# Self-attention: transposing the probabilities on VectorE in 32x32 squares with one quarter moved by DMA, and value products moved to the end of the step into other banks

**Profile.** The page is one execution under the profiler, slowest core; times in us unless marked ns, Lnnn a source line. Parts: engine busy times, 40 slices in busy tenths (PEclk is TensorE's granted clock), DMA queues, the critical chain, the costliest instruction groups (busy, mean ns, idle before and its releaser), DMA issues.

```text
span 1224.1 us, 33014 instructions
## 1 busy us (share of the span) xinstructions
PE 1203.3 (98%) x12420; PEld 958.1 (78%) x12420; DVE 753.1 (62%) x1813; ACT 639.7 (52%) x1260; POOL 586.2 (48%) x316
## 2 busy tenths in 40 slices
PE   7999999999999999999999999999999999999998
PEld 6877777777777777777777777889989987888786
DVE  4256756666666666765675664567666698637513
ACT  6456656566566656655665656643333347334231
POOL 6922433524425334243252359266656663564561
PEclk9999999999999999999999999999999999999999
DMA  7145555455555555555545542100000002232231
GB/s 285 36 135 135 152 141 154 124 139 149 130 142 138 133 146 135 130 148 138 149 125 139 154 124 79 62 2 2 2 3 2 19 21 86 92 99 86 91 133 69
DMA packets 85396, 129.43 MB, mean 106 GB/s; under 512 B 19536, under 2 KB 23888, under 8 KB 85328
## 3 DMA queue, kind: packets, MB, share of 16 engines
q1 hardware_dynamic: 79136, 119.81, 34.6%
q10 hardware_dynamic: 6192, 8.66, 2.9%
HBM read 61.28 MB, written 4.19 MB: 53 GB/s over the span
## 4 chain that ended last, share of the span: by engine, by line
PE 94%; DVE 3%; ACT 1%; issue 1%; DMA 0%; POOL 0%; POOLq 0%; SPq 0%; DVEq 0%
PE psum L218 43%; PE psum L2137 7%; PE psum L1784 7%; PE psum L1127 7%; PE psum L236 5%; PE psum L247 5%; PE psum L292 4%; PE psum L1116 3%; PE psum L1147 3%; PE psum L874 3%; PE psum L1166 1%; PE psum L1158 1%; PE psum L1176 1%; PE psum L278 1%; PE psum L1140 1%
## 5 line engine op out<-in xcount | busy, mean ns | idle before, releaser
L417 DVE CUSTOM_DVE_ANT_0 prob<-psum,mbias 128x512 f32<-128x512 f32 x256 | 165.4, 684 | 202.7 <-PE psum L236 202.7
L335 ACT ACTIVATE prob<-prob,nmx 128x512 f32<-128x512 f32 x256 | 182.6, 714 | 102.1 <-DVE nmx L417 69.7
L341 ACT ACTIVATE prob<-prob,rinv 128x512 f32<-128x512 f32 x256 | 176.2, 711 | 0.0
L440 DVE STREAM_TRANSPOSE blocks<-prob 128x512 f32<-128x512 f32 x240 | 163.1, 699 | 12.5 <-ACT prob L341 12.5
L595 POOL TENSOR_SCALAR ctx_a<-ctx_r 128x1536 fp32r<-128x1536 f32 x16 | 65.5, 4093 | 212.8 <-DMA ctx_r<-in_ctx 192.5
L366 ACT ACTIVATE V<-psum 128x512 f32<-128x512 f32 x120 | 71.7, 598 | 166.2 <-PE psum L218 166.2
L595 POOL TENSOR_SCALAR ctx_b<-ctx_r 128x1536 fp32r<-128x1536 f32 x16 | 65.5, 4092 | 190.6 <-PE psum L218 162.6
L218 PE MATMUL psum<-ctx_b,wk_h 128*128 128x512 f32 x384 | 127.3, 398 | 0.0
L218 PE MATMUL psum<-ctx_a,wk_h 128*128 128x512 f32 x384 | 126.8, 398 | 0.0
L218 PE MATMUL psum<-wv_h,ctx_b 128*128 128x512 f32 x384 | 124.8, 391 | 0.2 <-DVE K L432 0.2
L218 PE MATMUL psum<-wv_h,ctx_a 128*128 128x512 f32 x384 | 124.2, 390 | 0.2 <-DVE K L432 0.2
(11 more groups left out here) (242 smaller groups left out, 2821.7 us busy)
## 6 DMA issues: line engine op xcount, KB each, us to landing
turned<-blocks SPq DMA_DIRECT2D x840, 64.0 KB
ctx_r<-in_ctx SPq DMA_DIRECT2D x32, 768.0 KB
w_r<-in_L_ffn_W SPq DMA_DIRECT2D x64, 256.0 KB, 2.8
turned<-blocks ACTq DMA_DIRECT2D x120, 64.0 KB
xres<-in_x SPq DMA_DIRECT2D x16, 256.0 KB, 2.7
out<-tok SPq DMA_DIRECT2D x13, 256.0 KB, 3.6
tok<-in_x SPq DMA_DIRECT2D x3, 1024.0 KB, 11.9
mask<-in_mask_BxS_bf SPq DMA_DIRECT2D x32, 64.0 KB
```

The costliest lines, as they stand in the source:

```text
L335: act.activation(prob[:, r, :], prob[:, r, :], ACT.Exp, bias=nmx[:, r:r + 1], scale=-1.0, accum_out=rsum[:, r:r + 1]).then_inc(s_ex, 1)
L341: act.activation(prob[:, r, :], prob[:, r, :], ACT.Copy, scale=rinv[:, r:r + 1]).then_inc(s_pn, 1)
L417: dve.tensor_tensor_reduce(prob[:, r, :], S_bank[r], mbias[:, b, :], 1.0, 3.0e38, ALU.add, ALU.min, nmx[:, r:r + 1]).then_inc(s_mx, 1)
L440: dve.transpose(blocks[q % 2][:, :, r, :, :].rearrange("p g k n -> p k g n"), prob[:, r, :].rearrange("p (k g n) -> p k g n", g=4, n=HD)). ...
```

**Starting point.**

| | before |
|---|---|
| median of the timed runs | 1226.73 us |
| the profiled execution's own time | 1225.86 us |
| its span in the trace | 1224.1 us |
| TensorE matmul busy | 1203.3 us (98%) |
| VectorE busy | 753.1 us (62%) |
| ScalarE busy | 639.7 us (52%) |
| GpSimd busy | 586.2 us (48%) |
| chain that ended last | PE 94%, DVE 3%, ACT 1%, issue 1% |
| granted TensorE clock, mean | 0.998 |

**Reference program.**

```
def _L0_attn_ref(x, wq, wk, wv, wo):
    q = einsum('bsd,de->bse', x, wq) -> (heads, b, s, 32);  k, v likewise
    q = _rope(q, THETA);  k = _rope(k, THETA)
    scores = einsum('hbqd,hbkd->hbqk', q, k) * scale
    causal = tril(ones((s, s)))
    scores = where(causal, scores, -inf)
    attn = softmax(scores, axis=-1)
    o = einsum('hbqk,hbkd->hbqd', attn, v)
    return einsum('bsd,de->bse', o, wo)

x = x + _L0_xattn_ref(_layernorm(x), ctx_768, mask, Wq, Wk, Wv, Wo)
x = x + _L0_attn_ref(_layernorm(x), wq, wk, wv, wo)
x = x + _L0_ffn_ref(_layernorm(x), w_router, W1, b1, W2, b2)
```

**Modification.** For the first 13 of the 16 tiles (`TURNED = G - 3`) the scores are written with the batch of the query on the upper or lower half of the partitions. VectorE transposes the normalized probabilities in 32x32 squares with two instructions: the second half of the keys goes straight to `pX[:, 1]`, the first half to `squares`. Four DMAs of 64 KB on SyncE's queue move `squares` onto the lower half of each batch's partitions in `pX`. The square of early queries and late keys is masked by causality, and `pX` has zeros there from one memset. ScalarE's copies of the transposed probabilities fall away for these tiles. The value products of tile t-1 now stand last in TensorE's step, the transposed inputs go to bank 0, the value projection to bank 3, and VectorE's `dve_o` stands first in its step. The last three tiles keep the TensorE transposes.

```
@@ TensorE
+        TURNED = G - 3
+        def scores_by_batch(pe, ph):
+            pair, e = ph // 2 % 2, ph % 2
+            for n in range(DT):
+                for b in range(BPG):
+                    q = slice(b * SQ, (b + 1) * SQ)
+                    for r in range(4):
+                        ins = pe.matmul(bank[4 + r][q, n * SQ:(n + 1) * SQ],
+                                        q_T[pair][head_rows(r), n, e, q], k_T[pair][head_rows(r), n, e, q],
+                                        start=True, stop=True, tile_position=(r * HD, b * SQ))
+            return ins
+        def exchanged_values(pe, t, buf):
+            pe.wait_ge(s3_pX, 64 * t + 64)
+            settle(pe)
+            for n in range(DT):
+                for r in range(4):
+                    for b in range(BPG):
+                        rows, h = slice(b * SQ, (b + 1) * SQ), n * P + r * HD
+                        ins = pe.matmul(bank[b][head_rows(r), n * SQ:(n + 1) * SQ], v_s[rows, buf, h:h + HD],
+                                        pX[rows, :, r * DT + n, :], start=True, stop=True,
+                                        tile_position=(b * SQ, r * HD))
+            ins.then_inc(s3_PV, 1)
@@ def pe3(pe, t, ph):
             if units(t):
...
+                pe.wait_ge(s3_v, t + 1)
                 project_pair(pe, bank[3], pair, w_h, w_l, (2,))
-            if has(t - 1):
-                pe.wait_ge(s3_pn, t)
+            if has(t + 4):
                 at_least(pe, s3_od, t - 1)
-                pe.wait_ge(s3_v, t + 1)
-                for h in range(2):
-                    probabilities(pe, nxt, h).then_inc(s3_PT, 1)
+                pe_x(pe, t + 4, bank[0])
             if units(t):
                 project_pair(pe, bank[3], pair, w_h, w_l, (3,)).then_inc(s3_K, 1)
-            if has(t) and not scores_sooner:
+            if not scores_sooner:
...
-                scores(pe, ph).then_inc(s3_S, 1)
-            if has(t - 1):
-                pe.wait_ge(s3_pa, 2 * t)
-                settle(pe)
-                values(pe, nxt).then_inc(s3_PV, 1)
+                if isinstance(t, int) and t >= TURNED:
+                    scores(pe, ph).then_inc(s3_S, 1)
+                else:
+                    scores_by_batch(pe, ph).then_inc(s3_S, 1)
             if has(t - 2):
...
                 output_projection(pe, par).then_inc(s3_Wo, 1)
-            if isinstance(t, int) and t == 0:
-                pe.wait_ge(s3_v, 1)
-                project_values(pe, bank[1], 1).then_inc(s3_V, 1)
-            if has(t + 4):
-                pe.wait_ge(s3_rk, 2 * t + 6)
-                pe_x(pe, t + 4, bank[3])
-            if has(t + 1) and not (isinstance(t, int) and t == 0):
-                at_least(pe, s3_od, t)
-                pe.wait_ge(s3_v, t + 1)
-                project_values(pe, bank[1], ph + 1).then_inc(s3_V, 1)
+            pe.wait_ge(s3_rk, min(2 * t + 6, 2 * G) if isinstance(t, int) else 2 * t + 6)
+            project_values(pe, bank[3], ph + 1).then_inc(s3_V, 1)
+            if has(t - 1):
+                pe.wait_ge(s3_v, t)
+                at_least(pe, s3_od, t - 1)
+                if has(t + 4):
+                    pe.wait_ge(s3_xl, t + 5)
+                exchanged_values(pe, t - 1, nxt)
@@ def act3(act, t, ph):
+            if has(t - 2):
+                at_least(act, s3_Wo, t - 3)
+                act.wait_ge(s3_PV, t - 1)
+                src, high, _ = o_block(par)
+                copy(high, src).then_inc(s3_oa, 1)
...
-            if has(t - 1):
-                at_least(act, s3_PV, t - 1)
+            if isinstance(t, int) and t == G - 2:
+                act.wait_ge(s3_PV, t - 1)
                 for h in range(2):
-                    act.wait_ge(s3_PT, 2 * t - 1 + h)
+                    act.wait_ge(s3_PT, 2 * (t - 1 - TURNED) + 1 + h)
                     copy(p_place(h), bank[h]).then_inc(s3_pa, 1)
@@ VectorE
+        def dve_squares(dve, t, par):
+            by_block = sm[:, par].rearrange("p r l b (j k) -> p (r l b) j k", j=2)
+            dve.wait_ge(s3_pn, t + 1)
+            settle(dve)
+            at_least(dve, s3_PV, t)
+            for j, place in ((0, squares[:]), (1, pX[:, 1])):
+                dve.transpose(place, by_block[:, :, j, :]).then_inc(s3_sq, 1)
@@ def dve3(dve, t, ph):
+            if has(t - 2):
+                dve_o(dve, t - 2, par)
             if units(t):
                 rotate_low(dve, t)
...
+            if has(t - 1):
+                dve_squares(dve, t - 1, 1 - par)
...
+            if has(t + 4):
+                dve_x(dve, t + 4, ph, bank[0])
             if units(t):
                 rotate_high(dve, t)
             if not scores_sooner:
                 dve_masked(dve, t, par)
-            outputs_first = isinstance(t, int) and t in (1, 2, G - 4, G - 3)
-            if outputs_first:
-                dve_o(dve, t - 1, 1 - par)
-            if not scores_sooner:
                 dve_max3(dve, t, par)
-            if has(t - 1) and not outputs_first:
-                dve_o(dve, t - 1, 1 - par)
...
-            if has(t + 4):
-                dve_x(dve, t + 4, ph, bank[3])
@@ SyncE
-                sp.wait_ge(s3_XT, G)
-                load(sp, 0, 0, 0)
+                sp.wait_ge(s3_zero, 1)
+                for t in range(TURNED):
+                    sp.wait_ge(s3_sq, 2 * t + 2)
+                    for b in range(BPG):
+                        for i in range(2):
+                            sp.dma_start(pX[b * SQ:b * SQ + HD, i].rearrange("p u k -> p (u k)"),
+                                         squares[b * SQ + i * HD:b * SQ + (i + 1) * HD].rearrange("p u k -> p (u k)"))\
+                                .then_inc(s3_pX, 16)
+                    if t == TURNED - 2:
+                        sp.wait_ge(s3_XT, G)
+                        load(sp, 0, 0, 0)
```

More of the change, by code:

```diff
@@ L1088, in perceiver_layer @@
         r_cos, r_sin = (r_cos0, r_cos1), (r_sin0, r_sin1)
+        turned_at = m.at
         pT = m("pT", [P, 2, 4, 2, SQ], F32)
+        pX = Map(nc, turned_at)("pX", [P, 2, HEADS, HD], F32)
+        squares = m("squares", [P, HEADS, HD], F32)
+        assert m.at <= wo_at - 16 * 1024
         m = Map(nc, wo_at - 16 * 1024)
@@ L1103, in perceiver_layer @@
         s3_PT, s3_pa = sem("p3_PT"), sem("p3_pa")
+        s3_zero, s3_sq, s3_pX = sem("p3_zero"), sem("p3_squares"), sem("p3_pX")
         s3_PV, s3_oa, s3_od, s3_Wo, s3_x = sem("p3_PV"), sem("p3_oa"), sem("p3_od"), sem("p3_Wo"), sem("p3_x")
@@ L1205, in pe_before_last @@
             scores(pe, ph + 1).then_inc(s3_S, 1)
-            pe.wait_ge(s3_pa, 2 * t)
+            pe.wait_ge(s3_pa, 2 * (t - TURNED))
             values(pe, nxt).then_inc(s3_PV, 1)
@@ L1300, in act3 @@
                 at_least(act, s3_PV, t - 1)
-                copy(v_s[:, par, :], bank[1]).then_inc(s3_v, 1)
+                copy(v_s[:, par, :], bank[1 if isinstance(t, int) and t == 0 else 3]).then_inc(s3_v, 1)
+            if has(t - 2):
[3 more added lines that the diff above has]
+                copy(high, src).then_inc(s3_oa, 1)
             if isinstance(t, int) and t == G - 2:
@@ L1329, in act3 @@
                 act_exponential(act, t, par)
-            if has(t - 1):
-                at_least(act, s3_Wo, t - 2)
+                act.wait_ge(s3_Wo, t - 2)
                 act.wait_ge(s3_PV, t)
@@ L1335, in act3 @@
             if has(t + 4):
-                act_x(act, t + 4, ph, bank[3])
+                act_x(act, t + 4, ph, bank[0])
             if has(t) and not (isinstance(t, int) and t == G - 2):
@@ L1448, in dve_masked @@
             dve.wait_ge(s3_S, t + 1)
-            at_least(dve, s3_PT, 2 * t - 2)
+            if isinstance(t, int) and t - 2 >= TURNED:
+                dve.wait_ge(s3_PT, 2 * (t - 2 - TURNED) + 2)
+            else:
+                at_least(dve, s3_sq, 2 * t - 2)
             dve_mask(dve, par).then_inc(s3_ms, 1)
+        def dve_squares(dve, t, par):
[5 more added lines that the diff above has]
+                dve.transpose(place, by_block[:, :, j, :]).then_inc(s3_sq, 1)
         def dve_before_last(dve, t, par):
+            dve_o(dve, t - 2, par)
             dve_masked(dve, t, par)
@@ L1799, in pe_end @@
             output_projection(pe, PAR).then_inc(s3_Wo, 1)
-            pe.wait_ge(s3_pa, 2 * LAST)
+            pe.wait_ge(s3_pa, 2 * (LAST - TURNED))
             values(pe, 1 - PAR).then_inc(s3_PV, 1)
@@ L1814, in pe_end @@
             hidden_part(pe, first_hidden, 0, slice(0, 2 * P))
-            pe.wait_ge(s3_pa, 2 * G)
+            pe.wait_ge(s3_pa, 2 * (G - TURNED))
             values(pe, PAR).then_inc(s3_PV, 1)
@@ L1830, in act_end @@
             for h in range(2):
-                act.wait_ge(s3_PT, 2 * LAST - 1 + h)
+                act.wait_ge(s3_PT, 2 * (LAST - 1 - TURNED) + 1 + h)
                 copy(p_place(h), bank[h]).then_inc(s3_pa, 1)
@@ L1845, in act_end @@
             for h in range(2):
-                act.wait_ge(s3_PT, 2 * G - 1 + h)
```

(3 more changed lines are left out.)

**Estimate beforehand.** TensorE was taken to bound the self-attention steps: -10.3 us for the removed transposes + 3 us of waits on VectorE's loop = -7.3 us, about 1219.4 us, range 1214.5 to 1225.5 us.

**Effect.** Run time stayed within half a per cent, down by 0.16%.

| | before | after |
|---|---|---|
| median of the timed runs | 1226.57 us | 1224.34 us |
| ratio after/before, 95% interval | | 0.9984 [0.9977, 0.9992] |
| the profiled execution's own time | 1225.86 us | 1223.10 us |
| its span in the trace | 1224.1 us | 1221.3 us |
| TensorE matmul busy | 1203.3 us | 1192.2 us |

The kernel became 2.0 us faster (1226.57 x 0.0016), where 7.3 us were forecast. One of the fifteen launches of the changed kernel took 5511.28 us; the ratio goes without it. TensorE's busy time fell by 11.1 us, more than forecast, but its span only by 2.8 us: 8.3 us came back as idle time.

What follows compares the result with a forecast made beforehand.

Steps and rivals of the forecast that it cites:

- The transposes on TensorE: Eight transposes of the probabilities take about 0.79 us of each TensorE step; removing them from 13 steps saves 10.3 us.
- TensorE bounds the steps: In the self-attention TensorE waits only 1.7 us in 180 us, so it sets the step of 13.87 us.
- The slack of the banks: Banks 0, 2 and 3 hide about 2 us of VectorE's 5 us drift over 13 steps.
- The VectorE loop: VectorE's and GpSimd's cycle from rotation to next rotation exceeds TensorE's 13.08 us; 3 us return as TensorE waits.
- The DMAs cost nothing: The transfers have several microseconds before the value products, which now stand last, so nothing was counted for them.

**Why the prediction was wrong.**

The forecast was 7.3 us faster; the kernel became 2.0 us faster (ratio 0.9984, interval 0.9977 to 0.9992). The main cause: the ten steady steps (3 to 12) gained 8.75 us, but the start (steps 0 to 2) lost 5.1 us, since TensorE there waits on VectorE's list, and the drain behind step 12 lost 1.5 us. In the start TensorE stood idle for 6.2 us (1.43, 3.81 and 0.98 us) in place of 0.7 us, and 1.5 us more went to a lower clock behind the longest gap; the transposes taken out there give 1.6 us back. That makes 5.4 us, against 5.1 us measured. The forecast took the saving of the transposes for all 13 steps and put nothing down for the start and the drain. With the value projections of the first two steps put into other banks, the output weights split one step sooner and one mask taken first, the kernel took 1219.25 us, 5.1 us less than the changed kernel. That part of the lost gain is shown.

**The transposes on TensorE cost 0.79 us a step, 10.3 us in 13 steps: right in size, wrong in that every step would keep it.** Ten steps went from 145.32 to 136.57 us, 8.75 us. One of them had idle time at its end, 15.64 us before and 14.08 us after; the other nine gained 0.8 us each. With eight transposes a step put back on TensorE the ten steps took 145.12 us again, 0.95 us more for each step that had them, so the price of the transposes alone lies between 0.79 and 0.95 us. In steps 1 and 2 the saving was worth nothing: the transposes put back there left the start at 42.63 us against 42.61 us.

**TensorE bounds the steps, read off 180 us with 1.7 us of waits: right for the steps, not for the start after the change.** At the start the pipeline is empty, VectorE has one-time work (the shifts, 2.5 us for the split of the output weights), and it does mask and maximum ahead of the rotation. Before the change the value projection used bank 1, and TensorE stood idle 0.7 us in the whole start. Bank 3, its new place, is free only after the rotation: idle gaps of 1.43 us and 3.81 us. With banks 1 and 2 for these two projections the kernel took 1221.32 us, 3.0 us less.

**The slack of the banks hides about 2 us: the step that failed.** The forecast counted one slack for all steps and put nothing down for the start. A steady step of the changed kernel has it: VectorE's rotation out of bank 3 ended at 877.0 us, and the value projection began at 879.2 us. In step 1 there was none: bank 3 was wanted at 818.0 us and free at 821.7 us.

**The VectorE loop of 13.4 to 13.6 us costs 3 us: failed, both of its numbers.** The loop is about 12.9 us: with statistics added to VectorE that put the transposes 1.20 us later it became 14.09 us, and in the changed kernel it took 12.86 us in a step where VectorE was behind. And TensorE's shortened step is 13.65 us, not the 13.08 us of the sum, which took the length before from two rows 13.87 us apart; they stood just behind the start, and the next ones are 14.4 to 14.5 us apart. With 12.9 us against 13.65 us nothing drifts, and in the changed kernel TensorE waited for VectorE 0.3 us between 842 and 990 us. The mechanism itself, a loop longer than TensorE's step that first eats the slack and then makes TensorE wait, is real: with the statistics added, TensorE's steps stayed at 13.5 to 13.9 us for four steps and only then became 14.1 us. The 3 us charged there covered, by luck, part of what the start and the drain took, so that the range's upper end still held the time.

**The DMAs cost nothing: right for the changed kernel, with little to spare at the start.** As soon as the bank waits were gone, the value products of tile 0 waited 2.16 us for the exchange: two transposes on VectorE, four issues of 0.6 us one after the other on one queue, and 2.0 us from an issue to its landing (median of 52 in the changed kernel). The Trainium skill, "DMA: Bandwidth & Descriptors", section "Anatomy of one DMA", gives a transfer issued by GpSimd a fixed cost of about 2.0 us. The trace has the same time for these transfers, which SyncE issues. With VectorE's transposes in step 1 moved behind the rotation the kernel stayed at 1224.31 us, as the wait for the exchange grew by what the wait for the bank lost.

**Not in the sum: the order at the end.** In step 14 VectorE takes the low part of an output first, and it depends on the value products that now stand last in TensorE's step. The mask of tile 14 stood behind it: VectorE was idle for 1.82 us, then did 0.6 us of the low part, and began the mask at 996.35 us, though it had been free at 993.9 us. The drain is 1.1 us shorter with the mask first (43.81 to 42.69 us, both with the value banks changed). The rest of its growth is open. The drain before held a stretch at half clock (0.57 from 1010 to 1014 us) and the one after didn't, so at equal clock the growth is larger than 1.5 us, and no run took the remaining part by itself.

**Not in the sum: the clock.** Behind the gap of 3.81 us twelve products took 4.27 us in place of 2.73 us, at a mean granted clock of 0.71 from 822 to 825 us. So 1.5 us of the start's loss is the clock's. The Trainium skill, "TensorE: Matmul & The Clock Gate", section "What's actually happening", says that the clock follows how busy the engine has been recently. The trace agrees as far as this gap goes; but in three kernels with the first two value projections in other banks, all with the same two gaps (2.2 and 0.8 us), the same 36 products behind them took 7.22, 4.56 and 5.87 us, so the gap alone doesn't settle it.

**What to carry to other kernels.**

Work taken off the bounding engine is worth its price only in the steps where that engine is bound: sum the start, the steady steps and the drain of a pipeline apart, and read a step's length from several rows in its middle. When a result moves to another bank, look for who empties that bank in the first steps, where the emptying engine still has one-time work ahead of it in its list. Here a transfer between two dependent instructions cost its issues one after the other and about 2 us to its landing, and its slack has to be checked at the start too.

**What the runs showed of the hardware.**

Two transposes of 128x512 in 32x32 squares, which last 0.70 and 0.67 us, start 0.62 us apart, so the pair costs VectorE about 1.2 us a step and not 1.4 us. The scores, 32 products of the same size as before (64 records in the trace) that now change the half of the output partitions after every four instead of every eight, take 0.85 us from their start to the next work instead of 0.95 us; that the order is the reason was not tested by itself.
